# Splitting the first x and w in smaller steps between the first projection groups, and clearing two row ranges later

## The diff under test

The splits of w and x behind the first scales become separate steps: w in three (q, k, v), each x unit in two halves (one for each 128 of the 256 model dimensions). They no longer all stand ahead of the first group: only w's q step and x unit 0 do, the others stand between the groups, and x unit 3 behind the first turn. Group 0's matmuls wait for x half by half, groups 0 and 1 only for their own w step. GpSimd's last two memsets (four rows each of kb) wait until the scales are there.

```diff
--- before.py
+++ after.py
@@ -233,14 +233,15 @@
 
     order = [("load_w", 0, 0, FIRST_W)] + [("load_x", 0, 0, u) for u in range(NQ)] + [("load_w", 0, FIRST_W, PAIRS)]
     order += [("w_peak", 0, p) for p in range(FIRST_W)] + [("x_peak", 0, 0, u) for u in range(NQ)]
-    order += [("peaks", 0, 0, 1 + 3 * FIRST_W), ("scales", 0, 0, 1 + 3 * FIRST_W), ("w", 0, 0)]
-    order += [("x", 0, 0, u) for u in range(NQ)]
+    order += [("peaks", 0, 0, 1 + 3 * FIRST_W), ("scales", 0, 0, 1 + 3 * FIRST_W)]
     chunks = [("chunk", 0, *x[1:]) for x in ALL_CHUNKS[:AHEAD_CHUNKS]]
     groups = [("group", 0, g) for g in range(AHEAD_GROUPS)]
     values = [("values", 0, u) for u in range(NQ)]
     scores = [("scores", 0, i, u) for i in range(AHEAD_SLOTS) for u in range(2)]
-    order += groups[0:4] + chunks[0:4] + [values[0]] + chunks[4:6] + [("turn", 0, 0)] + chunks[6:8] + [groups[4], ("turn", 0, 1)]
-    order += scores[0:2] + [groups[5]] + scores[2:4] + [values[1]] + chunks[8:10] + [values[2]] + chunks[10:12] + [values[3], ("w", 0, 1)]
+    x, w = [("x", 0, 0, u) for u in range(NQ)], [("w", 0, 0, k) for k in range(3)]
+    order += [w[0], x[0], w[1], groups[0], x[1], groups[1], w[2], groups[2], x[2], groups[3]]
+    order += chunks[0:4] + [values[0]] + chunks[4:6] + [("turn", 0, 0), x[3]] + chunks[6:8] + [groups[4], ("turn", 0, 1)]
+    order += scores[0:2] + [groups[5]] + scores[2:4] + [values[1]] + chunks[8:10] + [values[2]] + chunks[10:12] + [values[3]] + [("w", 0, 1, k) for k in range(3)]
     return order
 
 
@@ -415,7 +416,7 @@
         MLAG = 3
         FIRST_PROJECTED = 1
         W_COLS = DF // W_PIECES
-        SHIFT_ROWS = 6
+        SHIFT_ROWS, EARLY_SHIFT_ROWS = 6, 4
         GUESS_BITS = float(0x5f3759df)
         CONSTS = 13
 
@@ -426,11 +427,11 @@
 
         def x_parts_ready(b, u):
 
-            return (x_split_late, DT * u + DT) if b else (x_split, u + 1)
-
-        def w_parts_ready(p):
-
-            return (w_split, p + 1) if p < FIRST_W else (w_split_late, 3 * (p - FIRST_W) + 3)
+            return (x_split_late, DT * u + DT) if b else (x_split, DT * u + DT)
+
+        def w_parts_ready(p, k=2):
+
+            return (w_split, 3 * p + k + 1) if p < FIRST_W else (w_split_late, 3 * (p - FIRST_W) + 3)
 
         def w_raw(p):
             return w_raw_first[:, p, :, :] if p < FIRST_W else w_raw_rest[:, p - FIRST_W, :, :]
@@ -451,7 +452,7 @@
             def load_x(b, u):
 
                 if b:
-                    sp.wait_ge(x_split, NQ)
+                    sp.wait_ge(x_split, NQ * DT)
                 sp.dma_start(x_raw[:, u, :, :],
                              xT[b:b + 1, :, :, QB * u:QB * u + QB].rearrange("b p d s -> (b p) d s")).then_inc(x_loaded[u], 16)
 
@@ -585,6 +586,8 @@
             for k, (dst, value) in enumerate(rows):
                 if k:
                     pool.wait_ge(shift_rows, k)
+                if k == EARLY_SHIFT_ROWS:
+                    pool.wait_ge(scaled, 1)
                 nc.gpsimd.memset(dst, value).then_inc(shift_rows, 1)
             pool.wait_ge(shift_rows, SHIFT_ROWS)
 
@@ -646,24 +649,24 @@
             def split_x(b, u):
 
                 act.wait_ge(scaled, 1)
-                nc.scalar.activation(x_hi[:, b, :, QB * u:QB * u + QB], x_raw[:, u, :, :], ACT.Copy,
-                                     scale=scale[:, X_PEAK[b]:X_PEAK[b] + 1].bitcast(F32)).then_inc(x_hi_done, 1)
+                for d in range(DT):
+                    nc.scalar.activation(x_hi[:, b, d, QB * u:QB * u + QB], x_raw[:, u, d, :], ACT.Copy,
+                                         scale=scale[:, X_PEAK[b]:X_PEAK[b] + 1].bitcast(F32)).then_inc(x_hi_done, 1)
 
             def split_x_part(u, d):
 
                 act.wait_ge(scaled, 3)
                 s = scale[:, X_PEAK[1]:X_PEAK[1] + 1].bitcast(F32)
                 nc.scalar.activation(x_hi[:, 1, d, QB * u:QB * u + QB], x_raw[:, u, d, :], ACT.Copy, scale=s).then_inc(x_hi_done, 1)
-                act.wait_ge(x_hi_done, NQ + DT * u + d + 1)
+                act.wait_ge(x_hi_done, NQ * DT + DT * u + d + 1)
                 nc.scalar.activation(x_raw[:, u, d, :], x_raw[:, u, d, :], ACT.Copy, scale=s).then_inc(x_full_done, 1)
 
-            def split_w(p):
+            def split_w(p, k):
 
                 act.wait_ge(scaled, 1)
-                for k in range(3):
-                    cols, s = slice(P * k, P * k + P), 1 + 3 * p + k
-                    nc.scalar.activation(w_hi[:, p, :, cols], w_raw(p)[:, :, cols], ACT.Copy,
-                                         scale=scale[:, s:s + 1].bitcast(F32)).then_inc(w_hi_done, 1)
+                cols, s = slice(P * k, P * k + P), 1 + 3 * p + k
+                nc.scalar.activation(w_hi[:, p, :, cols], w_raw(p)[:, :, cols], ACT.Copy,
+                                     scale=scale[:, s:s + 1].bitcast(F32)).then_inc(w_hi_done, 1)
 
             def split_w_part(p, k):
 
@@ -884,20 +887,20 @@
 
             def split_x(b, u):
 
-                dve.wait_ge(x_hi_done, b * NQ + u + 1)
-                nc.vector.scalar_tensor_tensor(out=x_lo[:, b, :, QB * u:QB * u + QB], in0=x_raw[:, u, :, :],
-                                               scalar=scale[:, X_PEAK[b]:X_PEAK[b] + 1].bitcast(F32),
-                                               in1=x_hi[:, b, :, QB * u:QB * u + QB], op0=ALU.mult,
-                                               op1=ALU.subtract).then_inc(x_split, 1)
-
-            def split_w(p):
-
-                for k in range(3):
-                    cols, s = slice(P * k, P * k + P), 1 + 3 * p + k
-                    dve.wait_ge(w_hi_done, 3 * p + k + 1)
-                    last = nc.vector.scalar_tensor_tensor(out=w_lo[:, p, :, cols], in0=w_raw(p)[:, :, cols],
-                                                          scalar=scale[:, s:s + 1].bitcast(F32), in1=w_hi[:, p, :, cols],
-                                                          op0=ALU.mult, op1=ALU.subtract)
+                for d in range(DT):
+                    dve.wait_ge(x_hi_done, DT * u + d + 1)
+                    nc.vector.scalar_tensor_tensor(out=x_lo[:, b, d, QB * u:QB * u + QB], in0=x_raw[:, u, d, :],
+                                                   scalar=scale[:, X_PEAK[b]:X_PEAK[b] + 1].bitcast(F32),
+                                                   in1=x_hi[:, b, d, QB * u:QB * u + QB], op0=ALU.mult,
+                                                   op1=ALU.subtract).then_inc(x_split, 1)
+
+            def split_w(p, k):
+
+                cols, s = slice(P * k, P * k + P), 1 + 3 * p + k
+                dve.wait_ge(w_hi_done, 3 * p + k + 1)
+                last = nc.vector.scalar_tensor_tensor(out=w_lo[:, p, :, cols], in0=w_raw(p)[:, :, cols],
+                                                      scalar=scale[:, s:s + 1].bitcast(F32), in1=w_hi[:, p, :, cols],
+                                                      op0=ALU.mult, op1=ALU.subtract)
                 last.then_inc(w_split, 1)
 
             def ffn_full(m, j):
@@ -977,13 +980,18 @@
 
                 kind, u = groups_of(m)[g]
                 b, p = m // PAIRS, m % PAIRS
-                pe.wait_ge(*x_parts_ready(b, u))
-                if g == 0:
+                if m or g:
+                    pe.wait_ge(*x_parts_ready(b, u))
+                if m == 0 and g < 2:
+                    pe.wait_ge(*w_parts_ready(p, g))
+                elif g == 0:
                     pe.wait_ge(*w_parts_ready(p))
                 bank = ring_bank(r)
                 cols, w = slice(QB * u, QB * u + QB), slice(P * "qk".index(kind), P * "qk".index(kind) + P)
                 terms = [(a[:, p, d, w], c[:, b, d, cols]) for d in range(DT) for a, c in ((w_hi, x_hi), (w_hi, x_lo), (w_lo, x_hi))]
                 for k, (lhsT, rhs) in enumerate(terms):
+                    if m == 0 and g == 0 and k % 3 == 0:
+                        pe.wait_ge(x_split, k // 3 + 1)
                     last = nc.tensor.matmul(bank, lhsT, rhs, start=(k == 0), stop=(k == len(terms) - 1))
                 last.then_inc(ring_ready, 1)
```

## What the kernel has to compute

```python
q = jnp.einsum('bsd,dhk->bshk', resid, W_Q)
k = jnp.einsum('bsd,dhk->bshk', resid, W_K)
v = jnp.einsum('bsd,dhk->bshk', resid, W_V)
scores = jnp.einsum('bqhc,bshc->bhqs', q, k) / sqrt(64)
probs = jax.nn.softmax(jnp.where(causal_mask, MASK_FILL, scores), axis=-1)
z = jnp.einsum('bhqs,bshc->bqhc', probs, v)
out = jnp.einsum('bqhc,chd->bqd', z, W_out) + b_out
x = _layernorm(x + out)
x = _layernorm(x + _L0_ffn_ref(x, ...))
```

## Baseline

| | before |
|---|---|
| median of 3 runs | 1750.07 us (1748.02 to 1750.34) |
| the profiled execution's own time | 1750.02 us |
| its span in the trace | 1748.0 us |
| PE busy | 1681.5 us (96%) |
| ACT busy | 1496.3 us (86%) |
| DVE busy | 1430.2 us (82%) |
| POOL busy | 1357.0 us (78%) |

### Profiler output for the unedited kernel

The page is one execution under the profiler, slowest core; times in us unless marked ns, Lnnn a source line. Parts: engine busy times, 40 slices in busy tenths (PEclk is TensorE's granted clock), DMA queues, the critical chain, the costliest instruction groups (busy, mean ns, idle before and its releaser), DMA issues.

```text
span 1748.0 us, 54055 instructions
## 1 busy us (share of the span) xinstructions
PE 1681.5 (96%) x21839; PEld 1152.9 (66%) x21839; DVE 1430.2 (82%) x3368; ACT 1496.3 (86%) x3169; POOL 1357.0 (78%) x833
## 2 busy tenths in 40 slices
PE   4999999999999999999999999999999999989997
PEld 2666666666666666666666666666666667667765
DVE  7989798978787888888888888888878783888785
ACT  4789999999999999999998999999999995445355
POOL 3778989898989898989897989897989896223233
PEclk9999999999999999999999999999999999999999
DMA  4013111111120202141212020202021242142210
GB/s 137 15 26 98 26 50 26 50 24 51 22 55 14 59 17 56 20 142 55 56 20 56 17 59 17 59 17 59 18 55 21 57 143 60 39 145 73 91 67 25
DMA packets 113209, 91.83 MB, mean 53 GB/s; under 512 B 73152, under 2 KB 100032, under 8 KB 111808
## 3 DMA queue, kind: packets, MB, share of 16 engines
q1 hardware_dynamic: 112960, 88.38, 18.7%
HBM read 33.82 MB, written 20.97 MB: 31 GB/s over the span
## 4 chain that ended last, share of the span: by engine, by line
PE 72%; ACT 14%; DVE 5%; issue 4%; POOL 2%; DMA 1%; SPq 1%; DVEq 0%; ACTq 0%; POOLq 0%
PE psum L1046 10%; PE psum L955 10%; PE psum L1016 10%; PE psum L1050 10%; PE psum L987 7%; PE psum L1074 6%; PE psum L1072 6%; PE psum L1076 6%; ACT p_parts L700 5%; ACT p_full L701 5%; PE psum L1001 4%; POOL p_parts L596 2%; PE psum L1052 1%; DMA ka<-ka 1%; ACT qa L686 1%
## 5 line engine op out<-in xcount | busy, mean ns | idle before, releaser
L596 POOL TENSOR_TENSOR p_parts<-p_full,p_parts 128x1024 f16<-128x1024 f32 (+1 forms) x640 | 1162.0, 1843 | 191.1 <-ACT p_full L701 189.2
L700 ACT ACTIVATE p_parts<-psum 128x512 f16<-128x512 f32 (+3 forms) x1280 | 723.3, 565 | 57.9 <-PE psum L1050 34.4
L701 ACT ACTIVATE p_full<-psum 128x512 f32<-128x512 f32 (+3 forms) x1280 | 730.3, 572 | 0.0
L767 DVE TENSOR_REDUCE row_max<-psum 128x1 f32<-128x512 f32 x768 | 484.4, 682 | 15.3 <-PE psum L1016 12.1
L1072 PE MATMUL psum<-v,p_parts 128*128 128x65 f16 x4352 | 486.4, 193 | 4.0 <-POOL p_parts L596 1.4
L1074 PE MATMUL psum<-v,p_parts 128*128 128x64 f16 x4352 | 487.9, 194 | 0.0
L1076 PE MATMUL psum<-v,p_parts 128*128 128x65 f16 x4352 | 485.5, 192 | 0.0
L1072 PEld LDWEIGHTS psum<-v,p_parts 128*128 128x128 f16 x4352 | 406.4, 97 | 77.8 <-POOL p_parts L596 6.3
L1074 PEld LDWEIGHTS psum<-v,p_parts 128*128 128x128 f16 x4352 | 402.3, 97 | 70.5
L1046 PE MATMUL psum<-qa,ka 128*128 128x512 f16 (+3 forms) x1280 | 443.4, 347 | 3.5 <-ACT p_full L701 3.0
L1050 PE MATMUL psum<-qb,kb 128*128 128x512 f16 (+3 forms) x1280 | 443.2, 347 | 2.1 <-DVE qb L780 2.0
(11 more groups left out here) (147 smaller groups left out, 2532.5 us busy)
## 6 DMA issues: line engine op xcount, KB each, us to landing
zT_dram<-z_T SPq DMA_DIRECT2D x16, 1024.0 KB, 4.7
qb<-qa SPq DMA_DIRECT2D x128, 64.0 KB, 2.0
ka<-ka SPq DMA_DIRECT2D x128, 64.0 KB, 1.9
shared_z<-zT_dram SPq DMA_DIRECT2D x4, 2048.0 KB, 9.1
x_hi<-zT_dram SPq DMA_DIRECT2D x4, 2048.0 KB, 9.7
shared_z<-xT_dram SPq DMA_DIRECT2D x8, 512.0 KB, 7.3
x_lo<-x_dram SPq DMA_DIRECT2D x8, 512.0 KB, 10.5
out_dram<-qa SPq DMA_DIRECT2D x8, 512.0 KB, 3.3
```

Of the source, the lines that this page charges most:

```text
L596: nc.gpsimd.tensor_tensor(p_lo[:, at % NP, cols], p_full[:, at % NP, cols], p_hi[:, at % NP, cols], ALU.subtract).then_inc(probs_split, 1)
L700: nc.scalar.activation(p_hi[:, at % NP, to], lane_bank(a)[:, P * f:QB], ACT.Exp, scale=1.0 / SCORE)
L701: nc.scalar.activation(p_full[:, at % NP, to], lane_bank(a)[:, P * f:QB], ACT.Exp, scale=1.0 / SCORE).then_inc(lane_read, 1)
L767: nc.vector.reduce_max(most, bank, AX.X).then_inc(ring_read, 1)
```

## Forecast, written ahead of the run

It took the opening's chain (first 55 us) to decide, TensorE being nearly full afterwards with the same work. The terms -1.63 + 0.8 + 1.35 = +0.5 us gave 1750.6 us, range 1748.0 to 1753.0 us.

## Timing with the edit

Change in run time: +0.18%.

| | before | changed |
|---|---|---|
| median | 1750.14 us (1747.83 to 1751.77, 20 runs) | 1753.06 us (1748.94 to 1755.08, 20 runs) |
| ratio to before | 1 | 1.0018, 95% interval 1.0012 to 1.0023 |
| the profiled execution's own time | 1750.02 us | 1748.94 us |
| its span in the trace | 1748.0 us | 1746.9 us |

The changed kernel is slower by about 3 us (0.18%; 2.1 to 4.0 us by the interval). It has to be kept in mind that its profiled execution is the fastest of its 20 runs, and even faster than the profiled one of before. So the two spans can't be compared; the openings can, stretch by stretch.

What follows compares the result with a forecast made beforehand.

Steps and rivals of the forecast that it cites:

- +2.15 us (0.8 and 1.35): VectorE's queue in the opening: group 3's eviction ends 0.8 us later; unit 3's split adds 1.35 us behind the first turn.
- -1.63 us: VectorE's 7x7 product (L850) before the scales: no longer held by GpSimd's late memsets, about 1.63 us off the chain.
- VectorE waits 2.5 us for group 0's eviction: VectorE, in order, idles where it split x before; group 3's eviction ends about 0.8 us later, counted from the scales.
- Unit 3's split: Behind the first turn, ahead of chunk maxima TensorE waits for: 1.35 us in two halves, nearly all on the chain.
- the likeliest case: TensorE's opening groups: 2 and 3 at the faster 0.25 us a matmul, total +0.5 us; within 0.2% had chance 0.86.
- the stated rival: Gaps keep TensorE slow through groups 2 to 5, over 1 us more each: 1754.5 us; any slower result had chance 0.06.

Runs made afterwards that it cites:

- the second run with fillers: Kernel before plus 10 filler matmuls (behind group 3, third chunk, first turn), run again on one chip: 1746.37 us against 1748.56 us, ratio 0.9989.
- 27 fillers: Changed kernel plus 27 additional 512-column matmuls in TensorE's waits, 8 of them behind group 4: 1749.68 us, ratio 1.0006 to the kernel before.
- the second run of the changed kernel: Changed kernel, nothing added, run again on one chip with the kernel before: 1751.44 us against 1748.56 us, ratio 1.0021.
- 19 fillers: Changed kernel plus 19 additional 512-column matmuls in TensorE's waits between groups and first chunks: 1749.79 us against the kernel before's 1748.79 us, ratio 1.0006.

## Review

### Why the prediction was wrong

The prediction said 1750.6 us in a range of 1748.0 to 1753.0, in effect no change; measured were 1753.06 us, 0.18% slower, inside the 0.2% that it called the same but clear of noise and just above the range. The main cause is the order of VectorE's work: the new steps alone, with the memsets left early, took 1752.42 us against 1748.79 us, so they cost 3.6 us, falls of the clock included (ratio 1.0023, 1.0014 to 1.0033), and the late memsets alone gave back 0.8 us (ratio 0.9996, 0.9987 to 1.0005). The prediction had +2.15 us (0.8 and 1.35) and -1.63 us for the two.

From the scales to the second turn (the small transpose of row maxima that TensorE waited for until 38.23 us before) the changed kernel needs 23.4 us even at TensorE's full clock, where the old order needs 20.0 to 21.1 us. Of that, 1.39 us is x unit 3's split, now behind the first turn, as moving it alone showed. The rest is read from the timelines, and no run isolates it: VectorE's waits (with unit 3 out of the way it still idles 0.63 + 1.31 + 0.41 = 2.35 us in this stretch, in the quickest profile of the old order 0.63 + 0.55 = 1.18 us), and its splits in halves, 1.41 us a unit of x against 1.22 us. On one chip the change cost 2.9 us, and 3.3 us with TensorE kept busy by additional matmuls (fillers) in both kernels, at mean clocks of 0.9958 and 0.9957. So the changed kernel's lower clock is not the main part of the difference; that it has no part is not shown.

- *The memsets hold VectorE's small product, and moving two of them saves 1.63 us: the mechanism held, the size did not.* The scales now come 2.30 us after the transposition of the peaks in every profile with late memsets. With the memsets early it was 3.89 us in the profile that the prediction read, but 3.21, 3.29 and 3.10 us in three others. The saving is 0.8 to 1.6 us, and the prediction took the largest case for the rule. The profile of the late memsets alone also loses about 1.1 us later in the opening: the granted clock fell (0.88 over 23 to 32 us), and VectorE waited 1.09 us for a product of v. A timeline of the old order with early memsets (the second run with fillers) shows where the rest went:

```profile
13.58 0.47 DVE L850 TENSOR_SCALAR top_diag<-ident,top 7x7 f32<-7x7 f32 x1
...
14.92 0.98 DVE L856 TENSOR_SCALAR scale<-bound 128x7 int32<-128x7 int32 x1
...
16.14 0.29 DVE L881 TENSOR_SCALAR q_scale<-qk_power,power 128x2 f32<-128x2 f32 x1
```

  Here the peaks come half a microsecond earlier. The small product (L850) slips in at the border between two memsets after 0.47 us; the next such instruction (L856, 0.17 us when free) then waits for the last memset, 0.98 us. Which instruction is held, and how long, hangs on when the peaks come, and so on when x lands.
- *VectorE waits 2.5 us for group 0's eviction and so ends the groups about 0.8 us later, counted from the scales: right in kind, but sized too low.* The wait is 2.64 us in the trace. With unit 3's split out of the way and the clock at 1.00, VectorE reached the second turn 22.05 us behind the scales; the old order took 20.95 us in the profile that the prediction read, 1.1 us less, but 20.02 us in another, 2.0 us less. So 1.1 to 2.0 us stand in place of 0.8 us. The difference between the two profiles of the old order is TensorE's start:

```profile
20.24 0.61 PE L987 MATMUL psum<-x_hi,w_hi 128*128 128x512 f16 x1 [5.55 <-DVE x_lo L888]
...
23.20 0.62 PE L987 MATMUL psum<-x_lo,w_hi 128*128 128x512 f16 x1
...
23.62 0.41 PE L987 MATMUL psum<-x_hi,w_lo 128*128 128x512 f16 x1
...
23.87 0.38 PE L987 MATMUL psum<-x_hi,w_hi 128*128 128x512 f16 x1
```

  In this execution of the old order (fillers come only behind group 3) the matmuls start 0.43 us apart up to 23.62 and then 0.21 us apart: 8 matmuls at the slow pace, against 13 in the profile of before. The old order, whose groups run back to back behind splits that are ready, gains a microsecond from an early rise of the pace. (The granted clock reads 1.00 from 20.2 to 25 us, at either pace, so the profile does not show what sets it.) In the new order the groups wait for the splits, and the second turn came 23.43 or 23.44 us behind the scales in all three profiles whose clock stayed up until then. "TensorE: Matmul & The Clock Gate" of the Trainium skill says in Part 1 that the number of slow matmuls at a start varies from run to run of one kernel; the traces agree, 13 and 8 for the same order.
- *Unit 3's split costs 1.35 us behind the first turn, nearly all of it on the chain: right.* With it in VectorE's idle time instead, the second turn came 1.39 us earlier behind the scales, and the timed ratio to before went from 1.0018 to 1.0012 without fillers, from 1.0006 to 0.9997 with them. Each of these ratios is known only to 0.0006 to 0.0009 (1.0 to 1.6 us), so the times fit 1.4 us, and the size is read from the timelines.
- *The groups keep to the faster pace, so the clock costs nothing in the likeliest case: this missed, though not as the stated rival feared.* Groups 2 and 3 did run at 0.25 us a matmul. The granted clock fell later, from about 33 to 39.6 us in the first profile of the changed kernel and from about 39.4 to 42.8 us in the second, whose stretches follow (us, busy us and count of PE, PEld, DVE, ACT and POOL, then the granted clock):

```profile
32.00:40.00 8.00, 4.85 (x36) 2.35 (x34) 7.79 (x21) 2.02 (x4) 0.00 (x0) 0.96 0.08 17
40.00:44.00 4.00, 4.00 (x30) 2.39 (x29) 1.96 (x4) 2.67 (x7) 1.40 (x1) 0.65 0.04 11
```

  In the first that cost 0.46 us up to the second turn (23.90 against 23.44 us with the clock at 1.00), in the second 1.58 us behind it (15.65 against 14.07 us). The steps without the late memsets lost 1.23 us up to the second turn under a fall (24.67 us against 23.44 us), and the old order with late memsets 1.1 us, as told above. So a fall cost 0.5 to 1.6 us in the opening, in both orders, and the prediction had put it at nothing. The rival's 1754.5 us was not reached as a median.

Put together, the first profiles of the two kernels give -1.59 + 2.95 = +1.36 us at the second turn, and this delay goes unchanged to the third. From the same marks the less favourable pair, the second run of the old order with fillers and the second run of the changed kernel, gives (2.30 + 23.43 + 15.65) - (3.29 + 20.02 + 14.07) = +4.0 us. The measured 3 us lie between. The failed step is the size of two terms of the sum, with the clock as a third that was put at nothing. The gain of the late memsets was taken as 1.63 us and is 0.8 us timed alone; the cost of the order was taken as 2.15 us and is 3.6 us timed alone. The sum came from one execution, in which the hold was the longest seen (3.89 us) and the slow matmuls of the old order the most (13).

That the steps carry the loss is shown, and so is unit 3's part. From the transposition of the peaks to the third turn, profiles with a clock of 1.00 took 39.8 us in the new order (27 fillers) and 37.4 to 38.9 us in the old one with early memsets, so 0.9 to 2.4 of the 3 us are there without any fall of the clock. How often each of these cases comes up in the timed runs is not known, since those leave no trace.

One rival is left: the late fall of the clock, near 1484 us, goes with about 3 us from the third turn to the end (1695.4 to 1696.5 us with it, 1692.2 to 1693.5 us without), and it came in one of four profiles of the old order and in six of seven of the new one. Eleven executions do not tell whether the change makes it more frequent. The filled runs speak against it, though few: at an equal mean clock of 0.996 the changed kernel took 1749.56 us and the kernel before 1745.46 us.

Why fillers speed both orders by about 2 us is open too. Of the old order without fillers and with early memsets there is one profile, and its opening shows no low clock; the one with late memsets does show it, so fillers may save such falls in either order.

### What to carry to other kernels

A split into small steps starts the first consumer earlier, but an engine that works in order then waits where it used to work ahead: compare its idle time before the join, and what is pushed behind the join, and not the start. Before a wait in one profile is booked as a gain, ask whether it hangs on a chance of arrival; a second profile or an edge between two instructions next to it tells. An idle engine beside the critical one can be tested as a cause by filling it, but the filler belongs into the kernel before as well: without that control the clock would have passed here as the cause of two of the three microseconds.

### What the runs showed of the hardware

A GpSimd memset held VectorE's TENSOR_SCALAR of seven elements a partition for up to 1.6 us (1.80 us against 0.22), while its TENSOR_REDUCE of 1024 elements a partition ran beside the memsets at 1.21 to 1.22 us. "SBUF — State Buffer" of the Trainium skill (section "SBUF: two separate sides") describes a pair of ports that GpSimd shares with some of VectorE's instructions, and that one of the two engines holds for a whole instruction while the other blocks; the traces agree, since the held small product ends at 15.91 us and the last memset at 15.90 us, and in the execution where the next instruction was held that one ends at 15.90 us and the memset at 15.87 us. I had not expected that the hold jumps from one small instruction to the next.

The granted clock fell in the changed kernel though TensorE, once its groups had begun, had no idle stretch over 2.53 us: it was busy for 3.76 us of 9, and then the clock stood at 0.57 over the next 8 us. With 27 fillers the same stretches show:

```profile
23.00:32.00 9.00, 7.55 (x39) 3.13 (x37) 8.37 (x16) 7.32 (x12) 0.00 (x0) 1.00 0.23 51
32.00:40.00 8.00, 7.23 (x53) 3.66 (x51) 7.79 (x21) 1.65 (x3) 0.00 (x0) 1.00 0.08 19
```

So in this execution TensorE, kept busy, stayed at the upper level (2.4 GHz) over the opening. With 19 fillers it fell behind the second turn all the same, to 0.57 from 40 to 44 us. What a fall cost does not follow from its length: about 6.8 us of it (33 to 39.6 us), in the changed kernel's first profile, delayed the second turn by 0.46 us, and about 3.4 us of it (39.4 to 42.8 us), in the changed kernel's second profile, the third turn by 1.58 us.
